# Two-block sequence model on one core: r's mix folded into two TensorE products, and three orders changed in the recurrent steps

### Which function is being tuned?

```python
x = layernorm(x, ln0_w, ln0_b)
for l in range(L):                                   # L = 4
    h = layernorm(x, ln1_w[l], ln1_b[l])
    hh = time_shift(h)                               # the token before
    xk = h * tmk[l] + hh * (1 - tmk[l])
    xv = h * tmv[l] + hh * (1 - tmv[l])
    xr = h * tmr[l] + hh * (1 - tmr[l])
    k = einsum('btc,oc->bto', xk, Wk[l])
    v = einsum('btc,oc->bto', xv, Wv[l])
    sr = sigmoid(einsum('btc,oc->bto', xr, Wr[l]))
    rwkv = sr * wkv(time_decay[l], time_first[l], k, v)   # a scan over the tokens
    x = x + einsum('bto,co->btc', rwkv, Wo[l])
    h = layernorm(x, ln2_w[l], ln2_b[l])
    hh = time_shift(h)
    xk = h * cmk[l] + hh * (1 - cmk[l])
    xr = h * cmr[l] + hh * (1 - cmr[l])
    kf = square(relu(einsum('btc,fc->btf', xk, Wck[l])))   # 512 hidden channels
    x = x + sigmoid(einsum('btc,oc->bto', xr, Wcr[l])) * einsum('btf,cf->btc', kf, Wcv[l])
```

### What was edited?

VectorE no longer mixes xr. At the start it scales the columns of Wr of all four layers with the mix weights into a second weight, and r of an item is then two products into one bank, Wr by the predecessor (`h1` shifted) and the scaled Wr by the difference (`dif1`). The semaphore `kvr_done` is split into `kv_projected` and `r_done`, and the first norm of an item waits for r of the item before. Two orders are changed besides: from step 3 on VectorE's scan of the denominator (`scan_bb`) comes behind the first mix of the feed-forward (`mix2(.., 0)`), and GpSimd's residual addition (`add_ffn`) waits for the output addition of VectorE (`x_mid`). The place of `add_ffn` in GpSimd's order, behind `state_num`, is the same, written at the end of one step in place of the start of the next.

```diff
@@ buffers
-        xr, xck = wk[:, 0:G], wk[:, G:2 * G]
+        wrm, xck = wk[:, 0:G].rearrange("p (l d) -> p l d", l=L), wk[:, G:2 * G]
@@ TensorE
             def kvr(n, i):
-                b, src = ((KCR, xk), (OV, xv), (RCV if n else CEN2, xr))[i]
-                pe.wait_ge(S["mixed1"], 3 * n + i + 1)
+                b = (KCR, OV, RCV if n else CEN2)[i]
+                if i == 2:
+                    pe.wait_ge(S["diff1"], n + 1)
+                    pe.wait_ge(S["wr_mixed"], L)
+                else:
+                    pe.wait_ge(S["mixed1"], 2 * n + i + 1)
...
-                pe.matmul(bank[b][:, :], wrwkv[:, n // NG, i, :], src, start=True, stop=True).then_inc(S["kvr_done"], 1)
+                l = n // NG
+                if i == 2:
+                    pe.matmul(seqs(bank[b][:, :]), wrwkv[:, l, 2, :], h1[:, :, 0:T], start=True, stop=False)
+                    pe.matmul(seqs(bank[b][:, :]), wrm[:, l, :], seqs(dif1), start=False, stop=True).then_inc(S["r_done"], 1)
+                else:
+                    pe.matmul(bank[b][:, :], wrwkv[:, l, i, :], (xk, xv)[i], start=True,
+                              stop=True).then_inc(S["kv_projected"], 1)
@@ ScalarE
             def floor_r(n):
-                act.wait_ge(S["kvr_done"], 3 * n + 3)
+                act.wait_ge(S["r_done"], n + 1)
@@ GpSimd
             for s in range(ITEMS):
-                do(add_ffn, s - 4)
                 do(shift2, s - 2)
                 do(state_den, s - 1)
                 do(state_num, s - 1)
+                if s >= 3:
+                    pool.wait_ge(S["x_mid"], s)
+                do(add_ffn, s - 3)
 
             A, Z = ITEMS - 2, ITEMS - 1
-            add_ffn(A - 2)
@@ VectorE
             def norm1(n):
                 l = n // NG
+                if n >= 1:
+                    dve.wait_ge(S["r_done"], n)
...
             last_hidden(0)
+            dve.wait_ge(S["wrwkv_in"], 16)
+            for l in range(L):
+                dve.tensor_scalar(wrm[:, l, :], wrwkv[:, l, 2, :], vec[:, l, MR:MR + 1], None,
+                                  ALU.mult).then_inc(S["wr_mixed"], 1)
             norm1(0)
             shift1(0)
             mix1(0, 0)
             last_hidden(1)
             mix1(0, 1)
-            mix1(0, 2)
...
             last_hidden(8)
-            mix1(1, 2)
             last_hidden(9)
 
             for s in range(2, ITEMS):
...
-                do(scan_bb, s - 1)
                 if s == 2:
+                    do(scan_bb, s - 1)
                     last_hidden(13)
                 do(mix2, s - 2, 0)
+                if s > 2:
+                    do(scan_bb, s - 1)
...
                 do(running_max, s)
                 do(key_minus_past, s)
-                do(mix1, s, 2)
```

More of the change, by code:

```diff
@@ L84 @@
     "h_done", "down_done", "x2_added", "ln0_affined", "decay_exp", "decay_neg", "centered1",
-    "squared1", "var1", "logged1", "rstd1", "normed1", "diff1", "mixed1", "kvr_done", "bias_done", "bias_taken",
+    "squared1", "var1", "logged1", "rstd1", "normed1", "diff1", "mixed1", "kv_projected", "r_done", "wr_mixed", "bias_done", "bias_taken",
     "pad1_set", "pad2_set", "r_bounded", "r_exp", "p_scanned", "y_done", "m_done", "z_done", "d_done",
@@ L1611, in mix1 @@
                 if n >= 1:
-                    dve.wait_ge(S["kvr_done"], 3 * (n - 1) + i + 1)
-                dve.scalar_tensor_tensor(out=seqs((xk, xv, xr)[i]), in0=seqs(dif1), scalar=vec[:, l, MK + i:MK + i + 1],
+                    dve.wait_ge(S["kv_projected"], 2 * n + i - 1)
+                dve.scalar_tensor_tensor(out=seqs((xk, xv)[i]), in0=seqs(dif1), scalar=vec[:, l, MK + i:MK + i + 1],
                                          in1=h1[:, :, 0:T], op0=ALU.mult, op1=ALU.add).then_inc(S["mixed1"], 1)
@@ L1617, in running_max @@
                 l = n // NG
-                dve.wait_ge(S["kvr_done"], 3 * n + 1)
+                dve.wait_ge(S["kv_projected"], 2 * n + 1)
                 p2 = pm.rearrange("p (s t) -> p s t", s=SEQ)
@@ L1651, in weigh_value @@
                 dve.wait_ge(S["e4_done"], n + 1)
-                dve.wait_ge(S["kvr_done"], 3 * n + 2)
+                dve.wait_ge(S["kv_projected"], 2 * n + 2)
                 if n == 0:
```

### What did one profiled run look like?

One profiled execution on the slowest core, in us unless ns is written; L12 is line 12 of the kernel. 1 busy time (PEld: TensorE's weight loads), 2 busy tenths in 40 slices (PEclk: granted clock), 3 DMA queues, 4 the chain that ended last, 5 costly groups with the idle time before them and its releaser, 6 DMA issues.

```text
span 978.6 us, 11330 instructions
## 1 busy us (share of the span) xinstructions
PE 931.6 (95%) x3178; PEld 486.3 (50%) x3178; DVE 645.6 (66%) x1281; ACT 459.8 (47%) x752; POOL 104.9 (11%) x87
## 2 busy tenths in 40 slices
PE   7999999999999999998999989899999999889998
PEld 2566656665666656665444633333333333334443
DVE  3555566566656566553544565899999999846665
ACT  3533233331433243331011224888888888785321
POOL 0000000000000000000000001233332424401000
PEclk9999999999999999998999999999999999999999
DMA  9200000000000003000555320000000000032333
GB/s 356 95 1 1 1 1 4 1 1 1 0 3 0 0 1 89 1 1 21 138 145 143 94 65 1 0 1 1 0 1 0 1 0 1 0 88 47 76 86 97
DMA packets 17504, 38.19 MB, mean 39 GB/s; under 512 B 2416, under 2 KB 2672, under 8 KB 16944
## 3 DMA queue, kind: packets, MB, share of 16 engines
q1 hardware_dynamic: 17456, 37.61, 13.9%
HBM read 36.16 MB, written 1.44 MB: 38 GB/s over the span
## 4 chain that ended last, share of the span: by engine, by line
PE 74%; DVE 11%; ACT 8%; issue 6%; DMA 0%; DVEq 0%; SPq 0%; ACTq 0%
PE bank L383 11%; PE bank L391 6%; PE bank L501 6%; PE bank L508 5%; PE bank L375 5%; PE bank L423 3%; PE bank L406 3%; PE bank L405 3%; PE bank L393 3%; PE bank L739 3%; PE bank L364 3%; PE bank L757 3%; PE bank L403 3%; PE bank L632 2%; PE bank L745 2%
## 5 line engine op out<-in xcount | busy, mean ns | idle before, releaser
L925 ACT ACTIVATE feat<-bank 128x512 f32<-128x512 f32 x128 | 75.7, 597 | 178.5 <-PE bank L383 178.3
L383 PE MATMUL bank<-stack,wfeat 128*128 128x512 f32 x256 | 127.5, 603 | 0.7 <-DVE stack L1446 0.7
L1452 DVE TENSOR_TENSOR scores<-bank,consts 128x384 f32<-128x384 f32 x128 | 71.0, 555 | 55.8 <-PE bank L393 53.3
L391 PE MATMUL bank<-feat 128*128 128x256 f32 x256 | 83.8, 409 | 4.7 <-DVE scores L1452 4.7
L1541 DVE SCALAR_TENSOR_TENSOR hh<-bank,gb 128x512 f32<-128x512 f32 x64 | 44.1, 690 | 55.1 <-PE bank L501 54.2
L916 ACT ACTIVATE stack<-bank 64x512 f32<-64x512 f32 x64 | 37.8, 591 | 87.7 <-PE bank L375 87.7
L632 PE MATMUL bank<-wk,wrwkv 128*128 128x512 f32 x128 | 62.8, 613 | 8.3 <-DVE wk L1715 7.0
L391 PEld LDWEIGHTS bank<-feat 128*128 128x128 f32 x256 | 40.4, 189 | 57.4 <-issue 36.8
L501 PE MATMUL bank<-nrm,wmoe 128*128 128x512 f32 (+1 forms) x128 | 67.1, 610 | 0.0
L508 PE MATMUL bank<-hh,wmoe 128*128 128x512 f32 x128 | 64.4, 593 | 0.0
L1458 DVE TENSOR_SCALAR den<-bank 128x4 f32<-128x4 f32 x64 | 10.3, 162 | 81.8 <-PE bank L406 81.8
(11 more groups left out here) (186 smaller groups left out, 1777.0 us busy)
## 6 DMA issues: line engine op xcount, KB each, us to landing
gb<-gates SPq DMA_DIRECT2D x96, 256.0 KB, 4.2
wrwkv<-in_wrwkv_dram SPq DMA_DIRECT2D x1, 3328.0 KB, 18.8
wgu<-in_wgu_dram SPq DMA_DIRECT2D x1, 1088.0 KB, 20.6
x<-in_x_dram SPq DMA_DIRECT2D x4, 256.0 KB, 4.9
wmoe<-in_keys_dram SPq DMA_DIRECT2D x1, 1024.0 KB, 9.5
wmoe<-in_vals_dram SPq DMA_DIRECT2D x1, 1024.0 KB, 11.4
out_dram<-x SPq DMA_DIRECT2D x4, 256.0 KB, 6.5
wdn<-in_wdn_dram SPq DMA_DIRECT2D x1, 576.0 KB, 21.5
```

Source lines behind the costliest of these rows:

```text
L383: pe.matmul(bank[FEAT[f % 2]][:, :], wfeat[:, h, :], stack[:, s, h, :], start=True, stop=True).then_inc(S["feat_done"], 1)
L391: pe.matmul(bank[SC][:, 0:T], fk[:, b * T:b * T + P], fq[:, b * T:(b + 1) * T], start=True, stop=True)
L925: act.activation(feat[:, p % 2, (f // 2) % 2, f % 2, :], bank[FEAT[f % 2]][:, :], ACT.Exp).then_inc(S["feat_exp"], 1)
L1452: dve.tensor_tensor(scores[:, i, :], bank[SC][:, 0:3 * P], causal, ALU.mult).then_inc(S["masked"], 1)
```

### What were the times without the change?

| | |
|---|---|
| median of 3 runs | 980.57 us |
| lowest, highest | 976.17, 984.98 us |
| profiled execution, its own time | 980.45 us |
| span of the profiled execution | 978.6 us |
| granted TensorE clock, mean | 0.991 |
| busy in the span | TensorE 931.6 us, VectorE 645.6 us, ScalarE 459.8 us, GpSimd 104.9 us |

### What did the forecast say?

The prediction took TensorE, working through 17 products in program order, to set the 16.71 us period. Per step +0.93 - 0.39 - 0.30 = +0.24 us, over 14 steps +3.4 us, gave 983 us, between 972 and 991 (within 1%: 0.70).

### Faster or slower?

The kernel needs nearly the same time, 0.33% more.

The changed kernel takes 985.67 us (median; 979.6 to 988.04), the kernel before 981.25 us in the same comparison. The medians lie 4.4 us apart; the ratio of the runs is 1.0033, 95% interval 1.0017 to 1.0048, which is some 3.2 us slower. The profiled execution spans 981.5 us (before 978.6).

The account below looks back on a forecast made before the run.

Parts of the forecast that it names:

- the second r product on TensorE: r costs two products, ahead of the variance and up projection: about 0.93 us more of TensorE per step.
- TensorE's wait before the up projection: TensorE stands 0.39 us for VectorE's mix; moving the scan behind the mix should make that wait vanish.
- the faster product ahead of the output projection: VectorE's product, no longer beside GpSimd's residual addition, falls from 1038 ns towards 742 ns, giving back up to 0.30 us.
- The step that failed: Before the up projection: the scan behind the mix lets the mix end about 1.1 us earlier, removing TensorE's 0.39 us wait.
- 14 steps at 0.24 us: Net cost of the pipeline's steps: +0.24 us each, +3.4 us over 14, less a little where other waits shrink.
- the scaled weights at the start: Four scaled weights made at the kernel's start, claimed small beside the steps' +3.4 us; no size given.
- the rival on the fast side: VectorE sets the period, so its 742 ns leave each step: 10 us, about 970 us; faster by over 1%: 0.14.
- ScalarE takes r later: Logarithm and relus slip, TensorE waits, all 0.93 us stays in 14 steps: 13 us, 993.5 us; slower by over 1%: 0.16.

### Why was the prediction right?

The prediction was 983 us, slightly slower but within 1%: one more TensorE product in each step, less the waits that go. Measured were 985.67 us, ratio 1.0033 (1.0017 to 1.0048). Direction and size came out right, the size in part by luck: two parts of the sum were not what it said, and one was not in it.

**The main cause: the second r product on TensorE.** With the whole change but only one of the two products the kernel took 972.07 us, ratio 0.990, and a recurrent step 16.04 us; with both a step is 16.89 us, before the change 16.71. The prediction priced the product at 0.93 us; 0.86 us is the price of one that follows another at once, and 0.85 us of it arrives in the step. Set against the kernel before, 0.67 us of it are made up for by idle time of TensorE that was there already, and 0.18 us a step remain. TensorE has 18 products in a step, 18 x 0.86 = 15.48 of 16.89 us; before it had 17, 14.62 of 16.71 us, so that 2.1 us a step were idle.

**What the orders give back.** The prediction took off 0.39 us for TensorE's wait before the up projection and 0.30 us for the faster product ahead of the output projection, 0.69 us. The two orders alone (the scan behind the mix, the addition on GpSimd held back), with r as before, give 0.67 us a step (16.71 to 16.04; 975.37 us, ratio 0.9927). The sum was right by luck, as the split was not: 0.55 us come from the mix ahead of the scan (from the start of r to that of the up projection it is 1.79 us in place of 2.34) and about 0.13 us from the addition held back (from the output product to the next r 7.66 us in place of 7.79). This split is read from the stretches of the step; with a single r neither order was run alone. The 0.39 us are the profile's idle time, which counts from the modelled end of the variance product; start to start that product and the wait behind it took 1.41 us, 0.55 more than a product. The product on VectorE that the held-back addition frees fell as expected, from 1038 ns on average to 691, but the output product starts no sooner after the up projection (6.59 us against 6.58): TensorE now stands for ScalarE's relu, so that from the up projection to the gate product it takes 4.01 us in place of 3.79, and that uses up what the output product gains. What is left is that the output product no longer has to wait: start to start with the next product it takes 0.85 us (700.25 to 701.10 in the trace of the changed kernel) in place of 0.97 (698.42 to 699.39 before).

**The step that failed: why the wait before the up projection went.** The prediction said that it goes because the mix moves ahead of the scan. In the changed kernel it would go without that: with the scan put back the step stays at 16.89 us (ratio 1.0015, 0.9997 to 1.0032), and with both orders put back it stays at 16.90 us (ratio 1.0008, 0.9985 to 1.0031). The second product stands in that wait. The slower product ahead of the output projection went without the order too: with r doubled and both orders put back, the addition comes early enough to miss it (0.68 us in place of 1.14). So the 0.67 us that the orders save, and the 0.67 us of the second product that the old waits hide, are the same idle time of TensorE, and it can be had only once: 0.18 us a step are left either way (0.86 - 0.67, but for rounding).

**The steps do not make the whole difference.** The prediction took 14 steps at 0.24 us, 3.4 us, called the scaled weights at the start small, and had no other term outside the steps. The trace shows +1.29 us over 14 steps, from the first gate product of the feed-forward to the fifteenth: twelve steady steps bring 1.78 us (202.75 against 200.97), since every fourth step took 16.86 us already and grows by only 0.03 us, and the first and the last step get 0.14 and 0.35 us shorter. Another 1.89 us lie ahead of them, between the first r product and the first gate product. There r of the first two items is doubled as well, 2 x 0.86 us, in a stretch in which TensorE is also busy with the last experts. The rest, 0.17 us, is nearly all a longer wait of TensorE ahead of the second r (1.46 us in place of 1.30), which is as long with one product and the orders of before. So the steps cost well under half of what was predicted, and a stretch that was left out made up for it. The scaled weights were indeed small: 0.87 us of VectorE for all four, and the first r starts no later.

**The rivals.** That VectorE sets the step was the rival on the fast side, at about 970 us. It falls: without VectorE's mix of r, and with one product and the old orders, the step is 16.71 us, as before (979.43 us, ratio 0.9985, 0.9963 to 1.0006). That ScalarE takes r later and all of the 0.93 us stays, 993.5 us, came true in its first half only: ScalarE's relus are late and hold TensorE for 0.34 us, but what that costs (0.22 us up to the gate product) the output product gains, as it no longer waits for VectorE. With a single r and the new orders they hold it just as long, so the doubling of r is not what makes them late: in both cases the up projection follows r and the variance without a gap, and in the trace of the changed kernel ScalarE is still at r's exponential (until 695.16) when the first up product is done.

The timed ratios of the four kernels with a doubled r (1.0008 to 1.0033) have intervals that overlap; that three of them share one step (16.89 to 16.90 us), and that it is 0.1 us longer where the addition is not held back (16.99 us), rests on one trace of each.

### What carries over to other kernels?

Before work is moved to the engine that runs in program order through the whole step, count its idle time in the step: here 2.1 of 16.7 us on TensorE (16.71 less 17 products of 0.86). A reordering that removes a wait and an added instruction that fills the same wait are worth that wait once, not twice; test them apart, since together they may show nothing and hide a change that gains by itself (0.9927 here). Relieving VectorE, busy for 93% of the time from 660 to 800 us, of 0.74 us a step gave nothing: none of TensorE's waits in the step was for that work.

### What did the runs show of the hardware?

In these traces VectorE and GpSimd hold each other up where both read two operands from SBUF. In the changed kernel with the addition not held back, GpSimd's addition ran from 697.87 to 699.59 us; VectorE's product, which takes 0.69 us alone, started at 698.95 and ended at 700.14, 0.55 us after the addition ended. In the kernel before, the addition ends at 697.82 and the product at 698.37, 0.55 us later again. With r doubled and both orders as before it is VectorE's shift that ends 0.54 us after the addition (697.22 and 696.68). The other way round, the addition took 1.72 us where VectorE's shift was still running when it started (until 698.45 in the first of these kernels), and 1.28 us where the addition came first. The Trainium skill, "SBUF — State Buffer", section "SBUF: two separate sides", calls the shared port pair an exclusive lock, kept for a whole instruction by the one that starts first; the trace agrees, as VectorE's instruction each time ends a fixed time after GpSimd's, whatever the overlap. Beside the scans of VectorE that read PSUM (two from 702.16 on in the changed kernel, 0.67 us each as otherwise) the same addition took 1.26 us and held nothing up.
